# The bias of the layer norm added by VectorE in place of GpSimd, on a rebuilt weight preparation

## The chip, the cores and the metric

The kernel runs on one NeuronCore of one Trainium2 chip. The metric is the device time of one execution in microseconds, from the first to the last instruction with what lies around it.

## The reference, cut to what matters

The input x has 128 × 32 tokens of 512 features. With LN a layer norm, aq an activation quantized to 8 bits by its row's largest magnitude, tq a weight quantized to three values by the mean magnitude of the matrix, and wq a weight quantized to 8 bits by row:

```
w_eff = fake_quant(weight + delta, codebook, exp(scale_log)) + delta       # delta = lora_B @ lora_A / 2
y     = x @ w_eff.T
n     = (y - mean(y)) * rsqrt(var(y) + 1e-5) * ln_w + ln_b                 # + ln_b is the bias of this case
q,k,v = aq(n) @ tq(Wq|Wk|Wv).T ;  rope ; softmax attention over sequences of 32
x1    = x + aq(attention) @ tq(Wo).T
z     = rms_norm(x1 @ W.T + 2 * routed_lora(x1)) * rmsnorm_weight          # top 2 of 8 experts
h     = silu(aq(z) @ wq(Wg).T) * (aq(z) @ wq(Wu).T)                        # 1376 wide
out   = x1 + aq(h) @ wq(Wd).T
```

## The kernel before, in words

The work has a preparation, done once, and a loop over 32 tiles of 128 tokens.

**The preparation** (all line numbers are those of the profile). SyncE issues the loads in the order constants (L272), the two LoRA factors (L273, L274), the condition weight (L275), the weights of the projections (L276, L277), two chunks of gate and up rows (L285), the second projection (L290 to L294); the later chunks wait until VectorE has finished `w_eff` (L295). TensorE makes delta (L859) and spreads scales over the partitions by multiplying a scaled identity with ones (L868, twice: once with the inverse scales, once with the scales). VectorE does nearly all the rest in one chain: delta out of PSUM (L585), weight + delta (L588), times the inverse scale (L591), the second scaled identity (L593), the code book comparison (L594 to L602), quant - norm + norm (L637, L638), times the scale (L641), plus delta (L643), the row means of `w_eff` and their subtraction (L646 to L649, so that the norm needs no mean later), the ternary weights of q, k, v and o in three passes (L664, L667, L670), the rotation tables (L674, L675), and the language bias (L680 to L682).

Then come 11 chunks of gate and up rows (128 rows, the last 96), in three buffers: load, largest magnitude and its inverse on VectorE (L689 to L699), scaling and rounding on ScalarE (L425), conversion to bf16 on GpSimd (L349), eight transposes on TensorE (L881), two evictions on ScalarE (L432). The four chunks of the down weight go the same way (L689, L462, L349, L897, L455). L711 makes the scaled identity of the row scales, 14 matmuls spread them (L904), VectorE evicts them (L721), and only then does TensorE start the first tile (L924).

**The loop.** Four tiles are in flight, one per slot s = 0 to 3, each in another of the 34 stages of `STAGES`; eight tiles go through each slot. The order of all stages over the four slots is one list written out by hand (`TURNS`, L208), and every engine follows this same list for its own part: each engine's queue is in order, and a stage that waits holds up what is behind it on that engine. The stages around the change are, for slot s:

- `cond`: TensorE multiplies the tile with `w_eff` (L924). `norm`: ScalarE squares and sums (L474); GpSimd makes the inverse root (L364, L366).
- `norm_g`: VectorE multiplies by the inverse root and ln_g, out of PSUM into `work` (L730); GpSimd adds ln_b (L369).
- `norm_round`: VectorE takes the largest magnitude (L733) and two small steps (L735, L737); ScalarE scales and rounds (L477).
- `y_T`: TensorE turns the tile (L912, a helper's line), ScalarE evicts (L480). `qkv`: TensorE (L933, L935), then VectorE applies the rotation (L746 to L748); `rope`: GpSimd adds the two halves (L372). `qk_T`: TensorE (L940, L912), GpSimd spreads the keys (L375).
- `out`: GpSimd adds the residual (L398), SyncE stores and loads the next tile.

In the list, `norm_round` comes a few stages after `norm_g` of the same slot: `(0,cond) (1,out) (0,norm) (2,gate_up1) (0,norm_g) (3,h_T) ... (1,cond) (0,norm_round) ... (1,norm_g) (0,qkv) (2,h_T) (3,out) (0,rope) (1,norm_round) (2,down) (1,y_T) (0,qk_T) (1,qkv)`. Later in a round come `(3,norm_g) ... (3,norm_round) (2,norm_g) (0,att) (1,scores) (3,y_T) (0,att_T) (2,norm_round) (1,softmax) (3,qkv) (1,prob_T) (2,y_T) (3,rope) (0,o) (2,qkv) (1,pv0)`.

Of the kernel before, what the change touches and what calls it, by code (L numbers as in the profile page):

```python
# [5 lines left out]
def adaln_attn_ffn_kernel(nc, d):  # L6
# [10 lines left out]
    NT, P, D = d["x_tok"].shape  # L17
# [28 lines left out]
    with ctx:  # L46
# [10 lines left out]
        consts = sb("consts", [P, d["consts"].shape[1]])  # L57
# [7 lines left out]
        mask_k, _, _ = const(G), const(HALF), const(NB * P)  # L65
# [24 lines left out]
        col_s = sb("col_s", [P, 2 * FC + KC])  # L90

# [5 lines left out]
        xt = [sb(f"xt{s}", [P, D]) for s in range(SLOTS)]  # L97
        work = [sb(f"work{s}", [P, D]) for s in range(SLOTS)]
# [4 lines left out]
        def carve(t, sizes):  # L103
# [96 lines left out]
        y_rstd, y_b, z_rstd = phase("rstd_pool", 2, 1, 2)  # L200
# [43 lines left out]
        BUFS = 3  # L244
        rows_end = 5 * KD + KC * (2 * D + 2 * KV)
        gu_f = [area_all[:, rows_end + b * 2 * D:rows_end + (b + 1) * 2 * D] for b in range(2)] + [quant[:, 0:2 * D]]
        gu_b = [x1[b][:, :].bitcast(bf16) for b in range(BUFS)]
        F2 = F + F % 2
        d_f = [t[:, b * F2:b * F2 + F] for t in (area_all, att_w) for b in range(2)]
        d_b = [area_all[:, 2 * F2 + b * F2 // 2:2 * F2 + (b + 1) * F2 // 2].bitcast(bf16)[:, 0:F] for b in range(2)]  # L250
        NCH = 2 * FC + KC
        scale_diag = area_all[:, 4 * KD - NCH * P:4 * KD]
        f_col, f_rec = [[sb(f"f_{w}{b}", [P, 2]) for b in range(BUFS)] for w in ("col", "rec")]
        pool_tick = sb("pool_tick", [P, BUFS])
# [9 lines left out]

        row_parts = [(gate_s, lo, hi) for lo, hi in FCH] + [(up_s, lo, hi) for lo, hi in FCH] + [(down_s, 0, D)]
# [3 lines left out]

        @block.sync  # L270
        def _(sp):
            sp.dma_start(consts[:, :], d["consts"]).then_inc(ld["consts"], 16)  # L272
            sp.dma_start(loraA, d["lora_A"]).then_inc(ld["lora"], 16)  # L273
            sp.dma_start(loraB, d["lora_B"]).then_inc(ld["lora"], 16)  # L274
            sp.dma_start(wg, d["w_cond"].rearrange("p g o -> p (g o)")).then_inc(ld["w"], 16)  # L275
            sp.dma_start(qkv_w, d["w_qkv"].rearrange("p c o -> p (c o)")).then_inc(ld["qkv"], 16)  # L276
            sp.dma_start(o_w, d["w_o"].rearrange("p c o -> p (c o)")).then_inc(ld["o"], 16)  # L277


            def load_rows(i, b, n):  # L280
                c = BUFS * i + b
                if not isinstance(i, int) or i:
                    sp.wait_ge(f_bf, c - 2)
                for j, name in enumerate(("ffn_wg", "ffn_wu")):
                    sp.dma_start(gu_f[b][0:n, j * D:(j + 1) * D],  # L285
                                 d[name][bass.ds(c, 1), 0:n, :].rearrange("a p n -> (a p) n")).then_inc(ld_f[b], 16)

            load_rows(0, 0, P)
            load_rows(0, 1, P)
# [5 lines left out]
            sp.wait_ge(w_eff_ready, 1)  # L295
            load_rows(0, 2, P)
            with sp.Fori(1, FC // BUFS) as i:
                for b in range(BUFS):
                    load_rows(i, b, P)
            load_rows(FC // BUFS, 0, P)  # L300
            load_rows(FC // BUFS, 1, FL)
            sp.wait_ge(cast_ready, 1)
            for c in range(KC):
                sp.dma_start(d_f[c], d["ffn_wd"][c]).then_inc(ld_d[c], 16)
# [13 lines left out]
            sp.wait_ge(delta_mm, 1)  # L318
            rounds(stage)
# [5 lines left out]
        def _(pool):  # L325
# [17 lines left out]
            def to_bf(c, b, dst, src, back=BUFS):  # L343
                pool.wait_ge(f_round, c + 1)
                if not isinstance(c, int) or c >= back:
                    pool.wait_ge(f_T, c - back + 1)
                if not isinstance(c, int):
                    nc.gpsimd.tensor_tensor(pool_tick[:, b:b + 1], neg_half[:, :], neg_half[:, :], ALU.add)
                nc.gpsimd.tensor_scalar(dst, src, 1.0, -MAGIC, ALU.mult, ALU.add).then_inc(f_bf, 1)  # L349

            for b in range(BUFS):
                to_bf(b, b, gu_b[b], gu_f[b])
            with pool.Fori(1, FC // BUFS) as i:
                for b in range(BUFS):
                    to_bf(BUFS * i + b, b, gu_b[b], gu_f[b])
            to_bf(FC - 2, 0, gu_b[0], gu_f[0])
            to_bf(FC - 1, 1, gu_b[1][0:FL, :], gu_f[1][0:FL, :])
            for c in range(KC):
                to_bf(FC + c, c % 2, d_b[c % 2], d_f[c], 2)

            def stage(s, k, it):
# [5 lines left out]
                if k == "norm_g":  # L367
                    pool.wait_ge(y_step.sem[s], y_step.done(it, 1))
                    nc.gpsimd.tensor_tensor(work[s][:, :], work[s][:, :], ln_b[:, :], ALU.add).then_inc(y_b.sem[s], 1)  # L369
# [34 lines left out]
        def _(act):  # L404
            A = nc.scalar.activation

            act.wait_ge(ld["qkv"], 16)
# [13 lines left out]
            def round_gu(c, b, n):  # L421
                act.wait_ge(f_scale, c + 1)
                for j in range(2):
                    r = gu_f[b][0:n, j * D:(j + 1) * D]
                    last = A(r, r, ACT.Copy, scale=f_rec[b][0:n, j:j + 1], bias=MAGIC)  # L425
                last.then_inc(f_round, 1)

            def out_gu(c, b, n):
                act.wait_ge(f_T, c + 1)
                for j, w in enumerate((w_gate, w_up)):  # L430
                    src = psum[2 * b + j][:, 0:256].bitcast(bf16).rearrange("p (k n) -> p k n", k=KC)[:, :, 0:n]
                    last = A(w[:, :, bass.ds(c * P, n)], src, ACT.Copy)  # L432
                last.then_inc(f_ev, 1)

            round_gu(0, 0, P)
            act.wait_ge(abs_sum, 4)
            for b in range(1, BUFS):
                round_gu(b, b, P)
                out_gu(b - 1, b - 1, P)
            with act.Fori(1, FC // BUFS) as i:  # L440
                for b in range(BUFS):
                    round_gu(BUFS * i + b, b, P)
                    out_gu(BUFS * i + (b - 1), (b - 1) % BUFS, P)
            round_gu(FC - 2, 0, P)
            out_gu(FC - 3, BUFS - 1, P)
            round_gu(FC - 1, 1, FL)
            out_gu(FC - 2, 0, P)

            def out_down(c):
                act.wait_ge(f_T, FC + c + 1)  # L450
                for q in range(3):
# [4 lines left out]
                    if full < m:  # L456
                        last = A(w_down[0:FL, FC - 1, c * P:(c + 1) * P], src[0:FL, full, :], ACT.Copy)
# [649 lines left out]
```

## Time and profile before

| what | us |
|---|---|
| median of 3 runs | 959.3 (957.78 to 960.17) |
| the profiled execution: its own time | 960.4 |
| its span, first to last instruction | 958.6 |
| preparation, up to the first matmul of the loop | 120.0 |
| one round of four tiles in the middle of the loop | 102.9 |

The profile is of one execution. Its span lies 1.8 us under the execution's own time, and that time 1.1 us over the median. "Busy" counts the time in which an engine runs an instruction; what stands in brackets behind a row of the timeline is the idle time of the engine before it and what ended that. In the view of windows the columns are the window, its length, the busy time of PE, PEld, DVE, ACT and POOL with their instructions, the granted TensorE clock, the busy share of the DMA engines, and GB/s.

### The profile page before, as it was taken

To read this page: it belongs to the slowest core of one execution; us is meant where nothing else is said; L and a number is where in the kernel's file an instruction comes from. 1 tells how busy PE (TensorE), PEld (TensorE's weight loads), DVE (VectorE), ACT (ScalarE), POOL (GpSimd) and SP (SyncE) were. 2 spreads that over 40 slices of the span, in tenths; PEclk is the share of its full clock that TensorE was granted. 3 is DMA by queue.
4 is the path that set the end of the run, shared out by engine and by line. 5 is a ranking of instruction groups with operands and counts; after the bars stand their busy time and mean duration, and the time that the engine had idled before them with its cause. 6 is when DMAs were issued, how large, how long until landed. Compare 5 with 4: busy or idle time off the path is not lost.

```text
span 958.6 us, 19640 instructions
## 1 busy us (share of the span) xinstructions
PE 815.6 (85%) x7717; PEld 444.5 (46%) x7789; DVE 733.5 (77%) x1698; ACT 506.4 (53%) x1001; POOL 494.0 (52%) x517
## 2 busy tenths in 40 slices
PE   5203578999899989999899989998999999998995
PEld 1102335554455445544555455444554455445552
DVE  4897439886888778877977698867877788779874
ACT  2027525565556555654656555655555465555563
POOL 3014234467536753576437743574367635764375
PEclk9755589999999999999999999999999999999998
DMA  9017200001100220012000210011001200130001
GB/s 329 27 54 247 97 1 2 1 1 66 67 2 1 67 67 2 1 46 88 2 2 20 81 35 1 1 67 67 2 1 66 67 2 1 34 99 2 2 4 41
DMA packets 20394, 42.32 MB, mean 44 GB/s; under 512 B 2720, under 2 KB 3264, under 8 KB 19792
## 3 DMA queue, kind: packets, MB, share of 16 engines
q1 hardware_dynamic: 19968, 40.21, 12.1%
q8 instruction: 61, 1.00, 0.4%
q0 software_dynamic: 336, 0.88, 0.4%
q14 instruction: 29, 0.24, 0.1%
HBM read 32.69 MB, written 8.39 MB: 43 GB/s over the span
## 4 chain that ended last, share of the span: by engine, by line
PE 60%; DVE 18%; ACT 9%; POOL 5%; issue 4%; DMA 3%; SPq 0%; POOLq 0%; DVEq 0%; ACTq 0%
PE bank L992 11%; PE bank L924 10%; PE bank L1009 9%; PE bank L912 5%; PE bank L1025 5%; PE bank L969 4%; PE bank L989 3%; PE bank L998 3%; PE bank L950 2%; ACT area L538 2%; PE bank L981 2%; DVE area L830 2%; DMA xT<-in_x_T 2%; DVE area L826 1%; ACT area L541 1%
## 5 line engine op out<-in xcount | busy, mean ns | idle before, releaser
L391 POOL TENSOR_TENSOR area<-area,up_s 128x512 f32<-128x512 f32 (+1 forms) x96 | 111.2, 1162 | 118.4 <-DVE area L826 118.0
L395 POOL TENSOR_TENSOR area<-area 128x512 f32<-128x512 f32 (+1 forms) x96 | 111.0, 1160 | 21.2 <-DVE area L830 17.4
L924 PE MATMUL bank<-w_eff,xT 128*128 128x512 f32 x256 | 115.9, 599 | 2.6 <-DMA xT<-in_x_T 1.7
L992 PE MATMUL bank<-w_c,area 128*128 128x512 f32 x256 | 115.1, 592 | 0.0
L538 ACT ACTIVATE area<-area,small 128x512 f32<-128x512 f32 (+1 forms) x96 | 64.9, 676 | 73.7 <-DVE area L826 73.7
L1009 PE MATMUL bank<-w_up,work_bf 128*128 128x512 bf16 (+1 forms) x376 | 89.9, 357 | 4.2 <-DVE area L830 3.5
L1009 PE MATMUL bank<-w_gate,work_bf 128*128 128x512 bf16 (+1 forms) x360 | 85.0, 356 | 6.4 <-ACT work_bf L534 5.5
L830 DVE SCALAR_TENSOR_TENSOR area<-area,bank 128x512 f32<-128x512 f32 (+1 forms) x96 | 60.5, 630 | 32.8 <-ACT area L538 32.8
L1025 PE MATMUL bank<-w_down,area 128*128 128x512 bf16 (+1 forms) x344 | 80.9, 384 | 5.1 <-ACT area L547 4.7
L826 DVE TENSOR_TENSOR area<-bank,gate_s 128x512 f32<-128x512 f32 (+1 forms) x96 | 60.2, 627 | 31.3 <-PE bank L1009 31.1
L372 POOL TENSOR_TENSOR area<-area 128x640 f32<-128x640 f32 x32 | 49.4, 1543 | 54.7 <-DVE area L748 54.7
L924 PEld LDWEIGHTS bank<-w_eff,xT 128*128 128x128 f32 x256 | 47.1, 190 | 58.6 <-issue 48.6
L541 ACT ACTIVATE area<-area,small 128x1376 f32<-128x1376 f32 x32 | 46.2, 1443 | 45.6 <-DVE small L846 45.6
L992 PEld LDWEIGHTS bank<-w_c,area 128*128 128x128 f32 x256 | 46.4, 190 | 45.8 <-issue 45.8
L375 POOL TENSOR_TENSOR area<-area,mask_h 128x512 f32<-128x512 f32 x32 | 33.3, 1039 | 61.3 <-ACT area L492 61.3
L1009 PEld LDWEIGHTS bank<-w_up,work_bf 128*128 128x128 bf16 x384 | 35.6, 98 | 46.7 <-DVE area L830 13.4
L507 ACT ACTIVATE work<-work,small 128x512 f32<-128x512 f32 x32 | 23.1, 722 | 63.3 <-DVE small L785 63.3
L1025 PEld LDWEIGHTS bank<-w_down,area 128*128 128x128 bf16 (+1 forms) x352 | 33.7, 99 | 44.7 <-ACT area L547 6.0
L369 POOL TENSOR_TENSOR work<-work,ln_b 128x512 f32<-128x512 f32 x32 | 40.8, 1274 | 26.3 <-DVE work L730 26.3
L1009 PEld LDWEIGHTS bank<-w_gate,work_bf 128*128 128x128 bf16 x384 | 34.2, 98 | 39.9 <-issue 10.1
L881 PE MATMUL bank<-ident_bf,x 128*128 128x128 bf16 (+1 forms) x88 | 11.1, 308 | 45.1 <-POOL x L349 45.1
L499 ACT ACTIVATE area<-area 128x512 f32<-128x512 f32 x64 | 38.3, 626 | 19.7 <-DVE area L753 19.7
(191 smaller groups left out, 1865.3 us busy)
## 6 DMA issues: line engine op xcount, KB each, us to landing
xT<-in_x_T SPq DMA_DIRECT2D x32, 256.0 KB, 2.8
xt<-in_x_tok SPq DMA_DIRECT2D x32, 256.0 KB, 3.0
out<-work SPq DMA_DIRECT2D x32, 256.0 KB, 2.0
area<-in_ffn_wd SPq DMA_DIRECT2D x4, 688.0 KB, 7.4
area<-in_ffn_wg SPq DMA_DIRECT2D x10, 256.0 KB, 2.6
area<-in_ffn_wu SPq DMA_DIRECT2D x10, 256.0 KB, 2.9
area<-in_w_qkv SPq DMA_DIRECT2D x1, 1536.0 KB, 15.2
consts<-in_consts SPq DMA_DIRECT2D x1, 1034.0 KB, 5.2
```

What stands on the lines that cost most here:

```text
L372: nc.gpsimd.tensor_tensor(rope_c[s], rope_c[s], rope_s[s], ALU.add).then_inc(qk.sem[s], 1)
L391: nc.gpsimd.tensor_tensor(hid_u[s][:, lo:hi], hid_g[s][:, lo:hi], up_s[:, lo:hi], ALU.mult).then_inc(hid_ok.sem[s], 1)
L395: nc.gpsimd.tensor_tensor(hid_u[s][:, lo:hi], hid_u[s][:, lo:hi], hid_t[s][:, lo:hi], ALU.mult).then_inc(hid_ok.sem[s], 1)
L538: A(hid_t[s][:, lo:hi], hid_g[s][:, lo:hi], ACT.Tanh, scale=steps[s][:, 11:12]).then_inc(gu_tanh.sem[s], 1)
L541: A(hid_g[s], hid_u[s], ACT.Copy, scale=q_scale[s][:, 3:4], bias=MAGIC + OFF).then_inc(hq.sem[s], 1)
L826: V.tensor_tensor(hid_g[s][:, lo:hi], B[0][:, 0:hi - lo], gate_s[:, lo:hi], ALU.mult).then_inc(gu_sc.sem[s], 1)
L830: V.scalar_tensor_tensor(hid_t[s][:, lo:hi], hid_t[s][:, lo:hi], 1.0, B[1][:, 0:hi - lo], ALU.add, ALU.mult).then_inc(gu_sc.sem[s], 1)
L912: last = TR(dst[:, i * P:(i + 1) * P], src[:, i * P:(i + 1) * P], idn)
L924: last = MM(B[1][:, :], xT[s][:, c, :], w_eff[:, c, :], start=c == 0, stop=c == KC - 1)
L992: MM(B[0][:, :], x1T[s][:, c, :], w_c2[:, c, 0:D], start=c == 0, stop=False)
L1009: last = MM(B[j][:, 0:hi - lo], work_bf[s][:, c, :], wt[:, c, lo:hi], start=c == 0, stop=c == KC - 1)
L1025: last = MM(B[0][:, :], hid_bf[s][0:n, f, :], w_down[0:n, f, :], start=f == 0, stop=f == FC - 1)
```

## The change

Two parts. In the loop, `ln_b` is added by VectorE at the head of `norm_round`, no longer by GpSimd in `norm_g`; the semaphore y_b is now VectorE's own.

```diff
                 if k == "norm_g":                                   # gpsimd
-                    pool.wait_ge(y_step.sem[s], y_step.done(it, 1))
-                    nc.gpsimd.tensor_tensor(work[s][:, :], work[s][:, :], ln_b[:, :], ALU.add).then_inc(y_b.sem[s], 1)
                 if k == "norm_round":                               # vector
+                    dve.wait_ge(y_step.sem[s], y_step.done(it, 1))
+                    V.tensor_tensor(w[:, :], w[:, :], ln_b[:, :], ALU.add).then_inc(y_b.sem[s], 1)
                     dve.wait_ge(y_b.sem[s], y_b.done(it))
                     V.tensor_reduce(sm[:, 1:2], w[:, :], AX.X, ALU.max, apply_absolute_value=True)...
```

The preparation is rebuilt. Loads on SyncE: the LoRA factors go first, the constants without 516 columns that nothing uses, four chunks of rows at once (the buffers are now the tiles' own `xt` and `work`), and later chunks wait for the transposes of the chunk four before:

```diff
-            sp.dma_start(consts[:, :], d["consts"]).then_inc(ld["consts"], 16)
             sp.dma_start(loraA, d["lora_A"]).then_inc(ld["lora"], 16)
             sp.dma_start(loraB, d["lora_B"]).then_inc(ld["lora"], 16)
+            sp.dma_start(consts[:, 0:head], d["consts"][:, 0:head]).then_inc(ld["consts"], 16)
+            sp.dma_start(consts[:, head:], d["consts"][:, head + skip:]).then_inc(ld["consts"], 16)
...
+                if c >= BUFS:                                       # BUFS = 4, was 3
+                    sp.wait_ge(f_T, c - BUFS + 1)
...
+                q = c - (FC - KC)
+                if q >= 0:
+                    sp.wait_ge(w_eff_mid, 1) if q < 2 else sp.wait_ge(cast_ready, 4)
+                    sp.dma_start(d_f[q], d["ffn_wd"][q]).then_inc(ld_d[q], 16)
...
             sp.wait_ge(delta_mm, 1)
+            sp.wait_ge(f_T, FC)
             rounds(stage)
```

(The two waits of `q` are an if and an else in the code.) GpSimd takes the second scaled identity, two passes of the ternary weights, the scaling and rounding of all chunks and the subtraction of the row means; its conversion to bf16 is gone, since the rounding constant now leaves the integer in the low half of each word and TensorE transposes that half:

```diff
+            nc.gpsimd.tensor_tensor(diag2..., rows(ident, KC * KC), cols(sl[:, 0:KC * KC], P), ALU.mult).then_inc(diag2_ok, 1)
+            pool.wait_ge(ste_ok, 1)
+            for j, (src, _) in enumerate(ternary):
+                pool.wait_ge(tern_scale, j + 1)
+                nc.gpsimd.tensor_scalar(src, src, 1.0, MAGIC, ALU.min, ALU.add).then_inc(tern_round, 1)
+            for j, (src, dst) in enumerate(ternary):
+                pool.wait_ge(tern_round, j + 1)
+                nc.gpsimd.tensor_scalar(dst, src, MAGIC - 1.0, -MAGIC, ALU.max, ALU.add).then_inc(cast_ready, 1)
+            for c, n in enumerate(gu_rows):
+                pool.wait_ge(f_scale, c + 1)
+                for j in range(2):
+                    r = gu_f[c % BUFS][0:n, j * D:(j + 1) * D]
+                    last = nc.gpsimd.tensor_scalar(r, r, rec_s[0:n, j * FC + c:j * FC + c + 1], MAGIC + OFF, ALU.mult, ALU.add)
+                last.then_inc(f_round, 1)
             for c in range(KC):
+                pool.wait_ge(f_scale, FC + c + 1)
+                nc.gpsimd.tensor_scalar(d_f[c], d_f[c], rec_s[...], MAGIC + OFF, ALU.mult, ALU.add).then_inc(f_round, 1)
+                if c == 0:
+                    pool.wait_ge(w_mean_ok, 4)
+                    for i in range(KC):
+                        last = nc.gpsimd.tensor_scalar(w_eff[:, i, :], w_eff[:, i, :], w_mean[:, i:i + 1], 1.0, ALU.add, ALU.mult)
+                    last.then_inc(w_eff_ready, 1)
```

ScalarE takes delta out of PSUM, the first pass of the ternary weights, the tables and the row means, no longer scales the chunks, and evicts six of the seven row-scale parts between the chunks of the down weight:

```diff
+            for c in range(KC):
+                A(delta[:, c * D:(c + 1) * D], psum[c][:, :], ACT.Copy, scale=0.5).then_inc(delta_ok, 1)
...
+            act.wait_ge(w_stats, 1)
+            for j, (src, _) in enumerate(ternary):
+                A(src, src, ACT.Copy, scale=wrecip[:, j:j + 1]).then_inc(tern_scale, 1)
+            for tab in (cos_t, sin_t): ...
+            act.wait_ge(w_eff_mid, 1)
+            for c in range(KC):
+                A(norm[:, c * D:(c + 1) * D], w_eff[:, c, :], ACT.Copy, scale=-1.0 / D, accum_out=w_mean[:, c:c + 1]).then_inc(w_mean_ok, 1)
```

VectorE keeps the code book chain and the magnitudes; weight + delta is one instruction per 512 columns out of PSUM:

```diff
             for c in range(KC):
-                last = V.tensor_scalar(delta[:, c * D:(c + 1) * D], psum[c][:, :], 0.5, None, ALU.mult)
-            step(V.tensor_tensor(wg, wg, delta, ALU.add))
+                dve.wait_ge(delta_ok, c + 1)
+                part = wg[:, c * D:(c + 1) * D]
+                last = V.scalar_tensor_tensor(part, psum[c][:, :], 0.5, part, ALU.mult, ALU.add)
...
-            V.tensor_tensor(diag3, rows(ident, KC * KC), cols(sl[:, 0:KC * KC], P), ALU.mult).then_inc(diag_ok, 1)
...
             V.tensor_tensor(w_eff.rearrange("p c o -> p (c o)"), quant, delta, ALU.add).then_inc(w_eff_mid, 1)
-            (row means, their subtraction, the ternary weights in three passes, the tables: all of L646 to L675 but L655 and L657)
+            for c, n in enumerate(gu_rows):
+                dve.wait_ge(ld_f[c % BUFS], 32 * (c // BUFS + 1))
+                scales(c, ..., gu_cols[0:n, :, c], gu_recs[0:n, :, c])
```

TensorE's matmuls are the same in number; the seven row-scale parts now go two by two behind the transposes of each chunk of the down weight, in banks 3 and 7, and the last behind all of them.

## Rows read from the trace of the kernel before

**Rows 1.** The page, busy time by engine over the whole span
```profile
PE 815.6 (85%) x7717; PEld 444.5 (46%) x7789; DVE 733.5 (77%) x1698; ACT 506.4 (53%) x1001; POOL 494.0 (52%) x517
```

**Rows 2.** Windows: the preparation, and one round in the middle of the loop
```profile
0.00:120.00 120.00, 43.15 (x173) 23.76 (x173) 83.33 (x130) 43.19 (x73) 27.00 (x37) 0.66 0.43 150
...
440.00:543.00 103.00, 96.22 (x947) 52.40 (x954) 81.35 (x197) 57.88 (x116) 58.36 (x60) 1.00 0.10 32
```

**Rows 3.** Timeline, first 64 us: start us, us, engine, line; in brackets idle before
```profile
9.54 7.19 PE L859 MATMUL bank<-xT 64*128 64x512 f32 x8 [9.54 <-DMA xT<-in_lora_B]
...
10.47 2.29 DVE L575 TENSOR_TENSOR area<-consts,sl 128x2048 f32<-128x2048 f32 x1
...
22.47 2.48 DVE L591 TENSOR_TENSOR area<-area,bank 128x512 f32<-128x512 f32 x4 [0.81 <-PE bank L868]
...
24.99 2.29 DVE L593 TENSOR_TENSOR area<-consts,sl 128x2048 f32<-128x2048 f32 x1
...
44.38 2.29 DVE L643 TENSOR_TENSOR w_eff<-area 128x2048 f32<-128x2048 f32 x1
...
63.34 1.22 DVE L689 TENSOR_REDUCE f_col<-area 128x2 f32<-128x1024 f32 x1
```

**Rows 4.** Timeline, 70 to 124 us: row chunks, row scales, the first tile's start
```profile
70.95 1.22 DVE L689 TENSOR_REDUCE f_col<-area 128x2 f32<-128x1024 f32 x1 [1.56 <-DMA area<-in_ffn_wu]
...
74.29 1.04 POOL L349 TENSOR_SCALAR x<-area 128x1024 bf16<-128x1024 f32 x1
...
74.55 0.81 DVE L691 TENSOR_SCALAR f_col<-f_col 128x2 f32<-128x2 f32 x1
...
89.64 1.22 DVE L689 TENSOR_REDUCE f_col<-area 96x2 f32<-96x1024 f32 x1 [0.96 <-DMA area<-in_ffn_wu]
...
91.43 3.09 DVE L711 TENSOR_TENSOR area<-consts,col_s 128x2816 f32<-128x2816 f32 x1
...
92.78 2.64 POOL L349 TENSOR_SCALAR x<-area 96x1024 bf16<-96x1024 f32 x1 [1.67 <-ACT area L425]
...
101.98 0.67 DVE L718 TENSOR_TENSOR area<-consts,col_s 128x512 f32<-128x512 f32 x1
...
110.75 8.48 PE L904 MATMUL bank<-area,consts 128*128 128x512 f32 x14 [1.61 <-ACT w_down L457]
...
120.02 4.56 PE L924 MATMUL bank<-w_eff,xT 128*128 128x512 f32 x10 [0.78 <-DVE down_s L721]
```

**Rows 5.** Page, part 5: the bias on GpSimd; busy, mean ns, idle before
```profile
L369 POOL TENSOR_TENSOR work<-work,ln_b 128x512 f32<-128x512 f32 x32 | 40.8, 1274 | 26.3 <-DVE work L730 26.3
```

**Rows 6.** Timeline around one bias of slot 1 (norm_round of 1), all engines
```profile
440.70 1.27 POOL L369 TENSOR_TENSOR work<-work,ln_b 128x512 f32<-128x512 f32 x1 [2.51 <-DVE work L730]
...
442.37 0.68 DVE L733 TENSOR_REDUCE small<-work 128x1 f32<-128x512 f32 x1
...
443.16 1.53 POOL L372 TENSOR_TENSOR area<-area 128x640 f32<-128x640 f32 x1
...
443.46 0.72 ACT L477 ACTIVATE work<-work,small 128x512 f32<-128x512 f32 x1 [0.46 <-DVE small L737]
...
444.24 0.40 PE L912 MATMUL bank<-ident_bf,work 128*128 128x128 bf16 x4
...
444.75 0.33 PE L940 MATMUL bank<-consts,area 128*128 128x128 f32 x1
```

**Rows 7.** Chain of waits around norm_round of slot 2: start us, us, what
```profile
461.88 0.60 DVE small L733
...
465.88 1.22 DVE area L765 x2
...
467.14 0.67 PE bank L969 x32
```

**Rows 8.** Timeline: VectorE around the bias of slots 3 and 0
```profile
457.65 0.75 DVE L730 SCALAR_TENSOR_TENSOR work<-bank,small,ln_g 128x512 f32<-128x512 f32 x1 [1.11 <-POOL small L366]
...
536.34 0.69 DVE L733 TENSOR_REDUCE small<-work 128x1 f32<-128x512 f32 x1 [0.70 <-POOL work L369]
```

More of the change, by code:

```diff
@@ L351, in _ @@
[L351 to L357, printed above, removed]
-            for c in range(KC):
-                to_bf(FC + c, c % 2, d_b[c % 2], d_f[c], 2)
+            pool.wait_ge(ld["consts"], 32)
+            pool.wait_ge(prep, 2)
@@ L436, in _ @@
[L436 to L447, printed above, removed]
@@ L449, in out_down, with out_rows @@
-            def out_down(c):
+            def out_rows(r):
+                dst, lo, hi = row_parts[r]
+                act.wait_ge(row_mm, r + 1)
+                A(dst[:, lo:hi], psum[ROW_BANKS[r % 2]][:, 0:hi - lo], ACT.Copy, scale=0.5 if dst is gate_s else 1.0).then_inc(row_ev, 1)
+            for c in range(KC):
                 act.wait_ge(f_T, FC + c + 1)
@@ L643, in _ @@
             V.tensor_tensor(w_eff.rearrange("p c o -> p (c o)"), quant, delta, ALU.add).then_inc(w_eff_mid, 1)
-            dve.wait_ge(w_eff_mid, 1)
-            step(V.tensor_reduce(w_mean[:, :], w_eff[:, :, :], AX.X, ALU.add))
-            step(V.tensor_scalar(w_mean[:, :], w_mean[:, :], 1.0 / D, None, ALU.mult))
-            for c in range(KC):
-                last = V.tensor_scalar(w_eff[:, c, :], w_eff[:, c, :], w_mean[:, c:c + 1], None, ALU.subtract)
-            last.then_inc(w_eff_ready, 1)
@@ L860, in _ @@
             last.then_inc(delta_mm, 1)
-            dg = diag
-            for n in range(2):
-                pe.wait_ge(diag_ok, n + 1)
-                if n:
-                    pe.wait_ge(near_col, 1)
-                    TR(psum[0][0:1, 0:P], cell[:, 1:2], ident).then_inc(near_row, 1)
-                for g in range(KC):
-                    last = MM(psum[4 + g][:, :], ones, dg[:, g * D:(g + 1) * D], start=True, stop=True)
-                last.then_inc(bc_mm, 1)
+            pe.wait_ge(diag_ok, 1)
@@ L870, in _ @@
+            for g in range(KC):
+                last = MM(psum[4 + g][:, :], ones, diag[:, g * D:(g + 1) * D], start=True, stop=True)
+            last.then_inc(bc_mm, 1)
+            pe.wait_ge(norm_ok, 1)
+            pe.wait_ge(diag2_ok, 1)
+            for g in range(KC):
+                last = MM(psum[4 + g][:, :], ones, diag2[:, g * D:(g + 1) * D], start=True, stop=True)
+            last.then_inc(bc_mm, 1)
             pe.wait_ge(abs_sum, 4)
             MM(psum[3][:, 0:4], ones, wabs[:, :], start=True, stop=True).then_inc(abs_tot, 1)
+            pe.wait_ge(near_col, 1)
```

251 lines of the change are left out of this document (109 added, 142 removed).

## The prediction

> **What bounds the kernel now.** The page's busy times come first [rows 1]: TensorE is busy for 85% of the span and VectorE for 77%, GpSimd for about half. That is a mean over two unlike stages, so the view of windows is next [rows 2]. In the 120 us of the preparation TensorE is busy for 43 us and VectorE for 83; in a round of the loop TensorE is busy for 96 of 103 us, VectorE for 81, GpSimd for 58. The loop is bound by TensorE, with some 7 us of stalls in a round, and each of those is a place where another engine is late. The preparation is one chain, mostly on VectorE. Then I read the timeline of the preparation [rows 3, 4], and for the bias the timeline and the chain of waits at each of its four places in a round [rows 6 to 8]. About 0.3% (3 us) is what a measurement of this kernel can tell from no change.
>
> **The preparation, step by step.**
>
> *Up to the product with the inverse scales.* It begins at 22.47 [rows 3], held by TensorE: the delta matmuls start at 9.54, when the second LoRA factor lands behind the constants, take 7.19, and the first scaled identity, ready at 10.47 + 2.29 = 12.8, waits for them. Now the factors are loaded first. Their landing is bounded by today's 9.5 and by nothing better than some 4 us (a start at about 1 and the 3 us of an undisturbed load, an estimate); I take 5.0. Delta then ends at 12.2, the identity's eight matmuls run from 12.8 and take about 5.7 (16.7 to 22.4 before), so the product starts at 18.5: a gain of 4.0, between 0 and 5. Weight + delta is now four instructions out of PSUM, 2.5 by the row of the product, which has the same shape; the 2.3 of the separate addition are gone. It hides beside these matmuls if the condition weight has landed by 14 to 15 us; if not, it eats the gain from its end on.
>
> *From there to `w_eff`.* The second scaled identity, 2.29 in the row at 24.99 [rows 3], leaves VectorE for GpSimd, which is idle there. Its copy of the identity and the four weight means move in, 0.6 together. `w_eff` was complete at 44.38 + 2.29 = 46.7 and is now at 46.7 - 4.0 - 2.3 + 0.6 = 41.0.
>
> *Ternary weights, tables, means.* VectorE spent 46.7 to 63.3 on them [rows 3]; all of these 16.6 us leave it. ScalarE's pass over 5120 elements per partition costs at most 0.72 per 512 [rows 6], 7.2 us, and starts before 30; GpSimd's passes begin only with `ste_ok`, at about 36.0. GpSimd converts 1024 elements in 1.04 [rows 4], so two passes of 5120 cost 10.4. But the same rows show the two engines shutting each other out. GpSimd's conversion at 92.78 took 2.64 in place of 1.04 and ended 0.9 after VectorE's L711, a product with two inputs in SBUF, had ended; and VectorE's tiny L691 at 74.55 took 0.81 and ended with the conversion of 74.29. So the last addition of `w_eff` (2.29) costs GpSimd its own length once: it is free for the chunks at 36.0 + 10.4 + 2.3 = 48.8. VectorE has by then taken the scales of the four chunks loaded in advance.
>
> *Eleven chunks of gate and up rows.* Before, VectorE's pace over the last seven was (89.64 - 70.95) / 7 = 2.67 [rows 4], three buffers in a ring of 8.0 us. The new ring has no scaling on ScalarE (1024 elements at 0.72 per 512 [rows 6], 1.4 less), two tiny instructions fewer (0.2), but holds the buffer through the eight transposes (about 1.0 more): 7.4 in all, over four buffers. Chunk 0 is scaled and turned by 48.8 + 2.2 = 51.0 (1.1 on GpSimd, 1.1 on TensorE), chunk 4 at 58.4, chunk 8 at 65.8, the last two 1.65 apart (VectorE's 1.22 and two small steps): 69.1.
>
> *Down weight and row scales.* L711's successor starts at 68.7, behind the first magnitude of the down weight; before it was 91.43. From there to the first tile it took 120.02 - 91.43 = 28.6 [rows 4]. Of this the seven row-scale parts (8.48) and their last eviction (0.8) were a tail by themselves, now they lie between the transposes: 19.3, and the first tile starts at 88.0. Against this, GpSimd is shut out for the 3.09 of L711 with the first chunk in hand, and subtracts the means of `w_eff` there (2048 elements, 2.1); the parts may not hide fully. In favour, ScalarE scales nothing any more. I take 88.0, with 84 and 95 as bounds. **The preparation gains 32.0**, between 25 and 36. Tiles are now loaded only after the last gate chunk, at about 69, some 19 us before they are wanted, so these DMAs on SyncE's queue cost nothing; if the chunks drag, they still stay 15 us behind the last need.
>
> **The bias.** GpSimd loses 1.27 per tile [rows 5]. VectorE gains one addition with both inputs in SBUF, 0.67 for 512 columns by the row at 101.98 [rows 4], plus 0.03 until the dependent reduction: 0.70, 32 times, 22.4 us of work. What counts is where it stands, place by place in a round:
>
> - Slot 1 [rows 6]: the reduction at 442.37 did not wait, the bias having been done at 441.97. Now it is 0.70 later; ScalarE had waited for it (0.46), and the turn on TensorE at 444.24 came as ScalarE ended. It moves by 0.70, and with it all that follows on TensorE. GpSimd without the bias takes the residual of slot 3 early and can start the rotation's sum, which stood at 443.16, at once; but that only brings forward the key's transpose at 444.75, which stands behind the delayed turn. Cost 0.70.
> - Slot 3 [rows 8]: before the next VectorE step, at 457.65, it was idle for 1.11, waiting for an inverse root that hangs on TensorE. The addition fits in. Cost 0.
> - Slot 2 [rows 7]: the reduction at 461.88 is itself on the chain, which stays on VectorE until the transposes of 465.88 let TensorE go on at 467.14. Cost 0.70.
> - Slot 0 [rows 8]: VectorE had waited 0.70 for GpSimd's bias and now spends 0.70 on its own. Cost 0, even where the addition first waits for a GpSimd instruction, since TensorE is then in a matmul of the condition.
>
> That is 1.4 per round, 11.2 in eight rounds; the first round starts with a single tile, whose chain has the bias on GpSimd in it, and gains 1.27 - 0.70 = 0.6. **The loop loses 10.6.** Bounds: 0 if all is absorbed, 22.4 if nothing is.
>
> The two engines' exclusion bears on this, too. The Trainium skill's page "SBUF — State Buffer", under "SBUF: two separate sides", says that a VectorE instruction with two SBUF inputs and a GpSimd instruction that reads SBUF take an exclusive lock, and whoever starts first keeps it to its end. The two rows of rows 4 agree. Applied by that rule, the sum stands if VectorE starts first at slot 1; the other order is the first rival.
>
> **The sum.** Against the profiled execution's own 960.4: 960.4 - 32.0 + 10.6 = 939.0. That execution lies 1.1 over the median of the runs, so I forecast 938 for the median.
>
> **Rivals.**
>
> 1. *The addition is shut out by GpSimd at slot 1.* The rotation's sum takes 1.53 and becomes ready at the moment at which VectorE comes to the addition, 442.4 [rows 6]. If GpSimd starts first, the addition waits 1.5 and TensorE's turn is 2.2 late, not 0.7: 8 × 1.5 = 12 more, 950. For it: the same engine's tiny instruction did wait so [rows 4]. Against: the addition is in order behind the rotation on its own engine and needs no signal, while GpSimd waits for one. Chance 0.14.
> 2. *The addition costs nothing.* TensorE's stalls of 7 us in a round could take it in, and GpSimd's relief brings transposes and loads forward: 938 - 10.6 = 927. Against: both costs lie on TensorE's own order. Chance 0.15.
> 3. *The preparation hardly gains, as GpSimd becomes its bound, and the kernel is slower.* The new GpSimd instructions (a factor per partition, float32 out) are not in this trace. If they run at the pace of its two-input ones, 1.27 per 512 [rows 5], and not 1.04 per 1024 [rows 4], its 29,000 elements per partition after 36.0 cost 72 us in place of 30. Then the ternary passes end near 64, the chunks (2.5 each) at 92, the down weight near 113, the first tile starts near 117: 960.4 - 3 + 10.6 = 968. It decides from about 2.3 ns per element on, where the gain falls under 10.6. Against: the one GpSimd row of the same kind is at 1.02. Chance 0.08.
> 4. *The preparation gains about 20*, as the ring of chunks is slower than 7.4 (the down weight's loads now come between the last chunks' loads) or the row scales do not hide: 950. Chance 0.13.
>
> **How the numbers follow.** The forecast has 0.50, its own range 931 to 946. The range takes in rivals 1, 2 and 4 and leaves out 3 and the far tails: 924 to 954. Faster: all but rival 3 and a thin tail, 0.89; within 0.3%: 0.03; slower: 0.08.
>
> **What would show it.** The first matmul of the loop at 88 (84 to 95), `w_eff` complete near 41, VectorE in a window of the preparation far below 83 us. GpSimd's scalings at about 0.5 to 0.6 per 512. In the loop a round of 104.3 in place of 102.9, VectorE at 84 us in it, GpSimd at 53; TensorE waiting some 0.7 more for ScalarE's rounding at slot 1 and for VectorE's transposes; the addition at 0.67, and not at 2. A round at 103 would make rival 2 right, one near 106 rival 1; a first tile after 100 would make the chain of the preparation wrong.

## The result and the profile after

The changed kernel takes 968.7 us (median of 4 runs, 965.1 to 970.6), the kernel before 958.5: the ratio is 1.0088, with a 95% interval of 1.0063 to 1.0112. It is slower by about 9 us, where 938 had been forecast. The profiled execution took 966.8, with a span of 965.0. The four runs lie in two pairs, 965.1 and 966.8 at a mean granted TensorE clock of 0.956 of full speed, and 970.6 twice at 0.950; the profile is of the faster pair.

First the same views of the page and of the windows as before [rows 1, 2]; in the windows the columns are the window, its length, and the busy time of PE, PEld, DVE, ACT and POOL.

```profile
PE 809.8 (84%) x7717; PEld 441.6 (46%) x7789; DVE 751.4 (78%) x1689; ACT 501.6 (52%) x1001; POOL 509.8 (53%) x503
```

```profile
0.00:120.00 120.00, 43.30 (x181) 23.06 (x182) 75.38 (x89) 38.76 (x73) 73.67 (x55) 0.67 0.42 148
440.00:543.00 103.00, 94.77 (x939) 51.63 (x946) 83.89 (x199) 56.85 (x116) 54.34 (x56) 1.00 0.10 32
```

In the preparation GpSimd went from 27 us busy to 74. VectorE went only from 83 to 75, although 16.6 us of its work had left, so some of its remaining instructions must have become longer. In the loop VectorE gained 2.5 us in the window and GpSimd lost 4.0, as the change says.

The timeline of the preparation shows where the time went (start us, us, engine, line):

```profile
5.29 7.19 PE L832 MATMUL bank<-xT 64*128 64x512 f32 x8 [5.29 <-DMA xT<-in_lora_B]
...
9.42 3.61 POOL L354 TENSOR_TENSOR w_down<-consts,sl 128x2048 f32<-128x2048 f32 x1 [0.56 <-DVE sl L580]
9.60 5.58 DVE L584 TENSOR_TENSOR area<-consts,sl 128x2048 f32<-128x2048 f32 x1
...
21.35 2.48 DVE L601 TENSOR_TENSOR area<-area,bank 128x512 f32<-128x512 f32 x4 [2.75 <-PE bank L836]
...
38.52 17.93 POOL L360 TENSOR_SCALAR area<-area 128x2048 f32<-128x2048 f32 x4 [25.49 <-DVE area L654]
40.97 4.21 DVE L660 TENSOR_TENSOR w_eff<-area 128x2048 f32<-128x2048 f32 x1
...
49.47 7.00 DVE L669 TENSOR_SCALAR col_s<-col_s 128x2 f32<-128x2 f32 x1
...
56.53 11.08 POOL L363 TENSOR_SCALAR w_qkv<-area 128x2048 bf16<-128x2048 f32 x3
...
67.69 7.08 POOL L363 TENSOR_SCALAR w_o<-area 128x2048 bf16<-128x2048 f32 x1
...
80.77 1.22 DVE L667 TENSOR_REDUCE col_s<-xw 128x2 f32<-128x1024 f32 x1 [16.93 <-DMA xw<-in_ffn_wu]
```

The factors landed at 5.29, and delta was done at 12.5, nearly as foretold. But GpSimd's second identity (L354) and VectorE's first (L584) ran into each other, and VectorE's took 5.58 in place of 2.29. Then GpSimd's two ternary passes (L360, L363) took 36.2 us for 10240 elements per partition, 3.5 ns per element, against the 1.02 that the forecast had put on them. VectorE's L669, two elements wide and 0.17 by itself, was shut out for 7.00 by one of them. That did not lengthen the preparation: VectorE had the scales of the first four chunks done at 63.8, and then stood idle for 16.93 until chunk 4 had landed, whose buffer came free only after GpSimd had scaled chunk 0 and TensorE had turned it. GpSimd was free for the chunks at 74.8, not at 48.8.

```profile
97.73 1.22 DVE L667 TENSOR_REDUCE col_s<-xw 96x2 f32<-96x1024 f32 x1 [3.03 <-DMA xw<-in_ffn_wu]
...
101.15 3.07 DVE L684 TENSOR_TENSOR area<-consts,col_s 128x2816 f32<-128x2816 f32 x1
101.33 4.18 POOL L373 TENSOR_SCALAR area<-area,rec_s 128x1376 f32<-128x1376 f32 x1 [0.53 <-DVE rec_s L671]
...
116.85 7.11 PE L904 MATMUL bank<-w_eff,xT 128*128 128x512 f32 x16 [0.90 <-ACT w_down L471]
```

The last chunk waited 3.03 for its load, and the identity of the row scales, L711's successor, started at 101.15 against 91.43 before [rows 4]. From there the rest took 15.7 in place of 28.6. So the first tile started at 116.85, 3.2 us earlier than before. The loop took 965.0 - 116.85 = 848.2 in place of 958.6 - 120.0 = 838.6: 9.6 us more.

In the loop, the place of slot 1 [rows 6] after the change:

```profile
439.94 1.27 POOL L414 TENSOR_TENSOR xw<-xw,x 128x512 f32<-128x512 f32 x1 [1.85 <-DVE xw L822]
...
442.26 0.69 DVE L704 TENSOR_TENSOR xw<-xw,ln_b 128x512 f32<-128x512 f32 x1
...
442.43 1.91 POOL L388 TENSOR_TENSOR area<-area 128x640 f32<-128x640 f32 x1 [1.22 <-DVE area L721]
442.98 0.69 DVE L706 TENSOR_REDUCE small<-xw 128x1 f32<-128x512 f32 x1
...
444.09 0.72 ACT L485 ACTIVATE xw<-xw,small 128x512 f32<-128x512 f32 x1 [1.19 <-DVE small L710]
...
444.87 0.40 PE L892 MATMUL bank<-ident_bf,xw 128*128 128x128 bf16 x4 [0.71 <-ACT xw L485]
445.10 0.28 PE L920 MATMUL bank<-consts,area 128*128 128x128 f32 x1
```

TensorE, which had gone on without a gap before, now waits 0.71 for ScalarE's rounding. VectorE's addition (L704) started first, at 442.26, and GpSimd's rotation sum (L388), started at 442.43, took 1.91 in place of 1.53: it was the one shut out. Slot 0, in the timeline of GpSimd and in that of VectorE:

```profile
432.28 1.27 POOL L411 TENSOR_TENSOR area<-area 128x512 f32<-128x512 f32 x1 [0.20 <-DVE area L803]
```

```profile
432.55 1.55 DVE L704 TENSOR_TENSOR xw<-xw,ln_b 128x512 f32<-128x512 f32 x1
434.13 0.69 DVE L706 TENSOR_REDUCE small<-xw 128x1 f32<-128x512 f32 x1
```

Here GpSimd started first and held VectorE off until 433.55; the addition then ran its 0.6 and ended at 434.10. The Trainium skill's rule in "SBUF — State Buffer", "SBUF: two separate sides" (whoever starts first keeps the shared port, the other blocks fully) agrees with both places. It does not fit every row of the preparation. The first instruction of GpSimd's pass alone stands so in the timeline:

```profile
38.52 7.10 POOL L360 TENSOR_SCALAR area<-area 128x2048 f32<-128x2048 f32 x1 [25.49 <-DVE area L654]
```

It ends at 45.62, and VectorE's last addition of `w_eff` (L660), which started inside it at 40.97, took 4.21 in place of 2.29 but ended at 45.18, before it. So VectorE was held up there, but not to the end of GpSimd's instruction; why is open.

The chain of waits at slot 2 [rows 7]:

```profile
462.17 0.61 DVE xw L704
...
466.89 1.22 DVE area L738 x2
...
468.16 0.67 PE bank L949 x32
```

The addition now stands on the chain itself, ahead of the reduction.

### The profile page after: what moved, and what is told of

It is laid out like the page before. It is cut to its first block, busy times and chain, and to the rows that moved or that the text cites. A ratio compares the mean times of both kernels' runs of the same rounds, so it can differ in the third digit from the quotient of the medians.

```text
span 965.0 us, 19508 instructions
## 1 busy us (share of the span) xinstructions
PE 809.8 (84%) x7717; PEld 441.6 (46%) x7789; DVE 751.4 (78%) x1689; ACT 501.6 (52%) x1001; POOL 509.8 (53%) x503
## 3 DMA queue, kind: packets, MB, share of 16 engines
q8 instruction: 62, 1.02, 0.5%
## 4 chain that ended last, share of the span: by engine, by line
PE 53%; DVE 22%; ACT 9%; POOL 8%; issue 4%; DMA 3%; SPq 0%; POOLq 0%; DVEq 0%
PE bank L972 11%; PE bank L989 9%; PE bank L904 8%; PE bank L892 5%; PE bank L949 4%; PE bank L969 3%; PE bank L1005 3%; PE bank L978 3%; PE bank L930 2%; ACT area L546 2%; PE bank L961 2%; POOL area L360 2%; DVE area L719 2%; DVE area L803 2%; DVE area L799 1%
## 5 line engine op out<-in xcount | busy, mean ns | idle before, releaser
L407 POOL TENSOR_TENSOR area<-area,up_s 128x512 f32<-128x512 f32 (+1 forms) x96 | 114.8, 1199 | 118.4 <-DVE area L799 118.0
L388 POOL TENSOR_TENSOR area<-area 128x640 f32<-128x640 f32 x32 | 52.3, 1634 | 79.8 <-DVE area L721 79.8
L858 PE MATMUL bank<-ident_bf,xw 128*128 128x128 bf16 (+1 forms) x88 | 11.1, 307 | 58.9 <-POOL xw L369 58.9
L892 PE MATMUL bank<-ident_bf,xw 128*128 128x128 bf16 x384 | 36.5, 221 | 24.2 <-ACT xw L485 18.1
L515 ACT ACTIVATE xw<-xw,small 128x512 f32<-128x512 f32 x32 | 23.1, 723 | 63.4 <-DVE small L758 63.4
L414 POOL TENSOR_TENSOR xw<-xw,x 128x512 f32<-128x512 f32 x32 | 40.8, 1274 | 28.1 <-DVE xw L822 28.1
## 6 DMA issues: line engine op xcount, KB each, us to landing
area<-in_w_cond SPq DMA_DIRECT2D x1, 1024.0 KB, 10.4
```

The source lines that it names most:

```text
L388: nc.gpsimd.tensor_tensor(rope_c[s], rope_c[s], rope_s[s], ALU.add).then_inc(qk.sem[s], 1)
L407: nc.gpsimd.tensor_tensor(hid_u[s][:, lo:hi], hid_g[s][:, lo:hi], up_s[:, lo:hi], ALU.mult).then_inc(hid_ok.sem[s], 1)
L892: last = TR(dst[:, i * P:(i + 1) * P], src[:, i * P:(i + 1) * P], idn)
```

## The experiments

Each set was timed beside the kernel before on the same chip, and the ratios are to it. The four kernels of the slots ran on another chip than the other experiments.

**The bias back on GpSimd, the rebuilt preparation kept.**

```diff
 norm_round (vector)
-                    V.tensor_tensor(w[:, :], w[:, :], ln_b[:, :], ALU.add).then_inc(y_b.sem[s], 1)
 norm_g (gpsimd)
+                    nc.gpsimd.tensor_tensor(work[s][:, :], work[s][:, :], ln_b[:, :], ALU.add).then_inc(y_b.sem[s], 1)
```

> The changed kernel with one part undone: GpSimd adds ln_b in norm_g again, the rebuilt preparation stays. Theory (the loop pays 1.4 us a round for the bias on VectorE, the preparation gains only the 3 us by which the first tile starts earlier, 116.85 against 120.02): the first tile still near 117, a round back at 102.9, a median about 10 under the changed kernel's 968.7, so 955 to 959, not slower than before. Rival (the bias is harmless and something of the rebuilt preparation, such as tiles that share one buffer, slows the loop): a round stays at 104.3 and the median at 966 or above.

Measured: 958.6 us, ratio 0.999 (0.998 to 1.000). The first tile starts at 117.05 and the span is 955.1, so the loop takes 838.1, as it did before the change. The rebuilt preparation leaves the loop alone and by itself gains next to nothing.

**The bias alone on VectorE, the old preparation kept** (the same edit the other way round, on the kernel before).

> The kernel before with the bias alone moved to VectorE, the preparation untouched. Theory (place by place: 0.70 at slots 1 and 2, nothing at 0 and 3): 10.6 more than before, 967 to 971, ratio about 1.011. Rival (the bias costs nothing): within 0.3% of before. Rival (nothing is absorbed, 32 times 0.70): 22 more, 980.

Measured: 969.9 us, ratio 1.0109 (1.0092 to 1.0125), which is the 10.6 us of the prediction. Both rivals fall.

**The bias slot by slot**, four kernels, each the changed kernel with one condition:

```diff
+                if k == "norm_g" and s not in (1, 2):               # gpsimd: waits and adds ln_b as before
+                    if s in (1, 2):     # (0, 3) ; (1,) ; (2,): these on VectorE, the other slots on GpSimd
                         V.tensor_tensor(w[:, :], w[:, :], ln_b[:, :], ALU.add).then_inc(y_b.sem[s], 1)
```

> The changed kernel with the bias on VectorE for slots 1 and 2 alone; GpSimd adds it for slots 0 and 3. Theory (the whole cost lies at slots 1 and 2, 0.70 each per round): as the changed kernel or up to 1 more, 968 to 970, ratio about 1.010. Rival (VectorE's total work decides, each addition costs its share): half of the 10 us, 963 to 965.

> The changed kernel with the bias on VectorE for slots 0 and 3 alone; GpSimd adds it for slots 1 and 2. Theory: no cost at slot 3 (idle time takes it in) nor at slot 0 (GpSimd's bias had been waited for as long, and TensorE is in a long matmul), a gain of 0.6 in the first round: 957 to 960, as with the bias on GpSimd throughout. Rival (VectorE's total work decides): 963 to 965.

> The changed kernel with the bias on VectorE for slot 1 alone. Theory: 0.70 a round, 5.6 in all, 963 to 966. Rival (at slot 1 GpSimd's relief, the rotation's sum starting earlier, gives the 0.7 back): 958 to 960.

> The changed kernel with the bias on VectorE for slot 2 alone. Theory: the reduction behind it is on the chain of waits, 0.70 a round, 5.6 in all, 963 to 966. Rival (a stall of TensorE further on takes it in): 958 to 960.

| bias on VectorE for slots | median us | ratio to before | 95% interval |
|---|---|---|---|
| none | 958.6 | 0.9990 | 0.9981 to 1.0000 |
| 0 and 3 | 957.3 | 0.9966 | 0.9953 to 0.9980 |
| 1 | 963.5 | 1.0040 | 1.0027 to 1.0054 |
| 2 | 964.9 | 1.0059 | 1.0043 to 1.0074 |
| 1 and 2 | 971.0 | 1.0112 | 1.0096 to 1.0129 |
| all four | 968.7 | 1.0088 | 1.0063 to 1.0112 |

The rows "none" and "all four" come from other sets of runs than the four between them, "none" from another chip. By the differences of the ratios, times 960, slots 1 and 2 cost 4.8 and 6.6 us against none, 11.7 together, give or take 1.6 to 1.8 each by their intervals. Slots 0 and 3 cost nothing. That they look a little better on VectorE than on GpSimd rests on two sets and is not shown. A price per addition, by VectorE's total work, is refuted: it would give 0 and 3 the same loss as 1 and 2.

The traces tell the price of each place more sharply. A round can be measured from slot 0's multiplication in `norm_g` (VectorE, L704 in these three kernels) to the next one. The third round, in the kernels with none, with slot 1 and with slot 2 on VectorE:

```profile
326.24 0.75 DVE L704 SCALAR_TENSOR_TENSOR xw<-bank,small,ln_g 128x512 f32<-128x512 f32 x1
...
428.05 0.75 DVE L704 SCALAR_TENSOR_TENSOR xw<-bank,small,ln_g 128x512 f32<-128x512 f32 x1
```

```profile
327.73 0.75 DVE L704 SCALAR_TENSOR_TENSOR xw<-bank,small,ln_g 128x512 f32<-128x512 f32 x1
...
430.23 0.75 DVE L704 SCALAR_TENSOR_TENSOR xw<-bank,small,ln_g 128x512 f32<-128x512 f32 x1
```

```profile
328.16 0.75 DVE L704 SCALAR_TENSOR_TENSOR xw<-bank,small,ln_g 128x512 f32<-128x512 f32 x1
...
430.68 0.75 DVE L704 SCALAR_TENSOR_TENSOR xw<-bank,small,ln_g 128x512 f32<-128x512 f32 x1
```

That is 101.8, 102.5 and 102.5 us. The same for the shortest round of each profiled execution, the sum of the six rounds from the second to the seventh, and the stretch from the first tile's start to the second round:

| bias on VectorE for slots | shortest round | six rounds | first tile to second round | granted clock, 125 to 230 us |
|---|---|---|---|---|
| none | 101.8 | 612.9 | 106.7 | 0.97 |
| 0 and 3 | 101.8 | 613.0 | 106.2 | 0.97 |
| 1 | 102.5 | 617.9 | 107.3 | 0.97 |
| 2 | 102.5 | 618.2 | 108.7 | 0.93 |
| 1 and 2 | 103.2 | 622.1 | 109.2 | 0.93 |
| all four | 103.3 | 622.5 | 106.3 | 0.98 |

In the shortest rounds slot 1 and slot 2 cost 0.7 us each and slots 0 and 3 nothing, as forecast. That slot 2 looks dearer than slot 1 in the medians, and "1 and 2" dearer than all four, goes with the stretch ahead of the six rounds, in which these two profiled executions were granted less of TensorE's clock (with slot 2 it was 0.50, the lower level of 1.2 GHz, from 126 to 136 us, where with none it was 0.72). No run here separates that from the change.

**The ternary passes without clamping.** This kernel leaves out the limits of the ternary weights, so it does not compute the reference; it serves for the time alone.

```diff
-                nc.gpsimd.tensor_scalar(src, src, 1.0, MAGIC, ALU.min, ALU.add)
+                nc.gpsimd.tensor_scalar(src, src, 1.0, MAGIC, ALU.mult, ALU.add)
-                nc.gpsimd.tensor_scalar(dst, src, MAGIC - 1.0, -MAGIC, ALU.max, ALU.add)
+                nc.gpsimd.tensor_scalar(dst, src, 1.0, -MAGIC, ALU.mult, ALU.add)
```

> The changed kernel, with GpSimd's two ternary passes doing a multiplication by 1 in place of the minimum with 1 and of the maximum with MAGIC - 1: the clamping of the ternary weights is left out, same sizes, same count. Theory (on GpSimd a minimum or maximum costs some 3.5 ns per element where multiply and add cost 1.0 to 1.3): the passes take 11 to 14 us in place of 36, they end near 52, the first tile starts near 95, and the median is near 947. Rival (the passes are slow for their size, their three-dimensional operands or VectorE's exclusion): no change, 968.

Measured: 943.9 us, ratio 0.984 (0.982 to 0.986). Timeline of this kernel:

```profile
39.13 6.96 POOL L360 TENSOR_SCALAR area<-area 128x2048 f32<-128x2048 f32 x4 [25.90 <-DVE area L654]
...
46.06 3.06 POOL L363 TENSOR_SCALAR w_qkv<-area 128x2048 bf16<-128x2048 f32 x3
...
49.09 1.89 POOL L363 TENSOR_SCALAR w_o<-area 128x2048 bf16<-128x2048 f32 x1
```

The second pass runs at 4.95 for 5120 elements, 0.97 ns each; the first takes 2.0 more, as it is shut out by VectorE's last addition of `w_eff` (2.29), which the prediction had counted. The first tile starts at 93.2, 23.6 earlier. Size, shape and exclusion are not the cause.

**Single GpSimd instructions**, in two kernels, at the head of its queue while VectorE has next to nothing to do (one instruction of 0.16 us in each kernel); all 128x512, float32 unless said.

```diff
+            nc.gpsimd.tensor_scalar(x1[1][:, :], x1[0][:, :], 1.0, MAGIC, ALU.min, ALU.add).then_inc(probe, 1)
+            nc.gpsimd.tensor_scalar(x1[2][:, :], x1[0][:, :], 1.0, -MAGIC, ALU.max, ALU.add).then_inc(probe, 1)
...
```

> The changed kernel with eleven GpSimd instructions of 128x512 put at the head of its queue, when VectorE does nothing; their results are thrown away. Theory: minimum and maximum forms take near 1.8 us each (3.5 ns per element), into float32 and into bf16 alike; multiply and add, add and add, or multiply alone near 0.55 to 0.7; the two-input multiplication 1.27. Rival (size or exclusion): all single-input forms take 0.55 to 0.7. All later work is some 15 us late, which says nothing.

Timeline of the first one, in program order: minimum-add, maximum-add, multiply-add, minimum-maximum, multiply-minimum, add-add, then into bf16 maximum-add and multiply-add, then minimum alone, multiply alone, and the two-input multiplication.

```profile
1.35 1.93 POOL L339 TENSOR_SCALAR x<-x 128x512 f32<-128x512 f32 x1
3.25 1.92 POOL L340 TENSOR_SCALAR x<-x 128x512 f32<-128x512 f32 x1
5.14 0.62 POOL L341 TENSOR_SCALAR x<-x 128x512 f32<-128x512 f32 x1
5.84 0.61 POOL L342 TENSOR_SCALAR w_gate<-x 128x512 f32<-128x512 f32 x1
6.54 1.96 POOL L343 TENSOR_SCALAR w_gate<-x 128x512 f32<-128x512 f32 x1
8.48 1.93 POOL L344 TENSOR_SCALAR w_gate<-x 128x512 f32<-128x512 f32 x1
10.38 1.91 POOL L345 TENSOR_SCALAR work_bf<-x 128x512 bf16<-128x512 f32 x1
12.27 0.61 POOL L346 TENSOR_SCALAR work_bf<-x 128x512 bf16<-128x512 f32 x1
12.85 1.49 POOL L347 TENSOR_SCALAR w_gate<-x 128x512 f32<-128x512 f32 x1
14.31 1.49 POOL L348 TENSOR_SCALAR w_gate<-x 128x512 f32<-128x512 f32 x1
15.78 1.03 POOL L349 TENSOR_TENSOR w_down<-x 128x512 f32<-128x512 f32 x1
```

My theory that a minimum or a maximum is slow fell: minimum with maximum takes 0.61, while add with add takes 1.93 and a multiplication alone 1.49. What decides is the pair.

> The changed kernel with GpSimd instructions of 128x512 at the head of its queue, results thrown away: add-multiply, multiply-multiply, maximum-minimum, subtract-multiply, multiply-maximum, add-maximum, multiply-subtract, maximum-multiply, and then three of 128x2048: minimum-add, multiply-add, minimum-maximum. Theory (some pairs have a fast path of about 1.2 ns per element, all others cost 3.7): add-multiply fast (the subtraction of the means took 0.68), the other pairs unknown; at 2048 minimum-add near 7.2, the other two near 2.1. Rival (the values or the size decide): multiply-add at 2048 is slow as well.

Measured: add-multiply 0.62 and multiply-multiply 0.62; maximum-minimum, subtract-multiply, multiply-maximum, add-maximum, multiply-subtract and maximum-multiply 1.91 to 1.94. At 2048 columns:

```profile
15.76 7.09 POOL L350 TENSOR_SCALAR w_gate<-w_down 128x2048 f32<-128x2048 f32 x1
22.93 1.90 POOL L352 TENSOR_SCALAR w_gate<-w_down 128x2048 f32<-128x2048 f32 x1
24.91 1.89 POOL L354 TENSOR_SCALAR w_gate<-w_down 128x2048 f32<-128x2048 f32 x1
```

These are minimum-add, multiply-add and minimum-maximum. Between 512 and 2048 columns the slow kind costs (7.09 - 1.93) / 1536 = 3.36 ns per element, the fast one (1.90 - 0.62) / 1536 = 0.83.

**The same three steps in fast pairs.**

```diff
-                A(src, src, ACT.Copy, scale=wrecip[:, j:j + 1])
+                A(src, src, ACT.Copy, scale=wrecip[:, j:j + 1], bias=MAGIC)
-                nc.gpsimd.tensor_scalar(src, src, 1.0, MAGIC, ALU.min, ALU.add)
+                nc.gpsimd.tensor_scalar(src, src, MAGIC + 1.0, MAGIC - 1.0, ALU.min, ALU.max)
-                nc.gpsimd.tensor_scalar(dst, src, MAGIC - 1.0, -MAGIC, ALU.max, ALU.add)
+                nc.gpsimd.tensor_scalar(dst, src, 1.0, -MAGIC, ALU.mult, ALU.add)
```

> The changed kernel, with the same three steps of the ternary weights dealt out in other pairs of operations: ScalarE multiplies and adds MAGIC in one, GpSimd does minimum and maximum (MAGIC + 1, MAGIC - 1) in one instruction and multiplies by 1 and adds -MAGIC in the other. Theory (the pair of operations decides, as in the run of single forms: minimum with maximum 0.61 us and multiply with add 0.62, minimum with add 1.93): the two passes take 12 to 14 us in place of 36, the first tile starts near 93, the median is 942 to 947. Rival (any minimum or maximum is slow on operands of this size and shape): the first of the two passes stays at 18 us and the median is near 956.

Measured: 943.6 us, ratio 0.985 (0.982 to 0.987). The passes take 7.19 and 4.98, and the first tile starts at 91.2, 25.6 earlier than in the changed kernel. The whole computation is back; it costs what the version without clamping cost.

**Fast pairs, and the bias on GpSimd.**

> As f1, and ln_b added by GpSimd as in the kernel before. Theory (the two effects are independent and add): 10 under f1, 933 to 936, ratio to the kernel before about 0.974. Rival (with the preparation shorter the loop's stalls fall elsewhere, and the bias on VectorE is hidden): within 3 us of f1.

Measured: 932.6 us, ratio 0.973 (0.972 to 0.975), 11 us under the kernel with the bias on VectorE. The two effects add.

**And the second identity later**, so that it no longer meets the first:

```diff
             pool.wait_ge(prep, 2)
+            pool.wait_ge(diag_ok, 1)
```

> As f2, and GpSimd waits with the second scaled identity until VectorE has finished the first (diag_ok). In the changed kernel the two ran into each other: GpSimd started at 9.42 and took 3.61, VectorE's took 5.58 in place of 2.29. Theory (that collision is 3.3 us on the chain of the preparation): the product with the inverse scales starts 3 us earlier, the first tile too, the median is 3 under f2. Rival (the code book values or the load of the condition weight end last there): within 1 us of f2.

Measured: 930.5 us, ratio 0.970 (0.969 to 0.972), the fastest kernel here. Its timeline:

```profile
9.55 2.29 DVE L588 TENSOR_TENSOR area<-consts,sl 128x2048 f32<-128x2048 f32 x1
...
12.01 3.61 POOL L355 TENSOR_TENSOR w_down<-consts,sl 128x2048 f32<-128x2048 f32 x1 [3.20 <-DVE area L588]
...
12.46 3.24 DVE L594 TENSOR_SCALAR cbk<-cbk,cbx 128x128 f32<-128x128 f32 x1
...
18.36 2.48 DVE L605 TENSOR_TENSOR area<-area,bank 128x512 f32<-128x512 f32 x4
```

VectorE's identity is back at 2.29, the product with the inverse scales starts at 18.36 in place of 20.74, and the first tile at 89.5 in place of 91.7. The 2.1 us between the two medians fit (the two ratios make it 3.2), but their intervals touch, so it is the trace that carries this step. The gain was 2.2 and not 3.3: TensorE's matmuls, which start as soon as delta is done, end only at 18.3. And the collision has moved, not gone: GpSimd's identity now shuts out VectorE's scaling of the code book (L594, 3.24 in place of 0.29), and weight + delta ends at 18.2, just under the same mark.

## Why the prediction was wrong, point by point

- *The loop loses 10.6*: right, in the sum and by place. The loop lost 9.6 in the profiled execution, and the bias alone cost a ratio of 1.0109. In the shortest rounds slots 1 and 2 pay 0.7 each, as foretold, and 0 and 3 do not. The addition took 0.63 to 0.69, and 1.55 at slot 0, where it first waits for GpSimd. The first round gained its 0.6 as well: from the first tile to slot 1's first multiplication it took 11.0 with the bias on GpSimd and 10.4 with it on VectorE, on the same preparation.
- *Rival 1*, the addition shut out at slot 1: it did not happen; VectorE started 0.17 ahead, and in all eight rounds it was GpSimd's sum that took 1.91 to 1.92 there in place of 1.53. *Rival 2*, the addition for nothing: refuted by the runs of one slot. *Rival 4*, a slower ring: true in part. Over the last two chunks VectorE waited up to 3.03 for loads, very likely since the down weight's loads are issued between theirs (the last chunk's second load, issued at 89.98, was waited for until 97.73; before, issued at 86.71, until 89.64), and the eleven chunks took 26.3 us from GpSimd's start to L684, not 19.9. But the down weight and the row scales took 15.7, not 19.3, so together they cost 2.8 more.
- *The factors first*: right, 5.29 against 5.0.
- *The second identity on GpSimd "which is idle there"*: wrong. GpSimd was idle, but the port it shares with VectorE was not free; VectorE's identity took 3.3 longer, and the product started at 21.35, not 18.5. The prediction had found the exclusion and applied it to the ternary passes and to the bias, but not here. With what the slow pass took from VectorE's last addition, `w_eff` was complete at 45.2, not near 41.
- *GpSimd's two passes cost 10.4*: this is the step that failed. The price, 1.04 per 1024 from L349 [rows 4], is that of multiply with add; the passes pair minimum with add and maximum with add and cost 3.5 ns per element, 36.2 in all. The 28.9 us by which the first tile missed are 2.5 by which the passes started late (38.5, not 36.0), 23.5 for the passes (36.2, not 12.7 with the 2.3 for the exclusion) and 2.8 behind them. With fast pairs the same kernel has its first tile at 91.2, 25.6 earlier, against 88.0 foretold, and takes 943.6, inside the forecast's range. The 2.3 for the exclusion came with the fast forms (7.19 and 6.96 for a first pass in place of about 5) and not with the slow ones, where VectorE was the one held up.
- *Rival 3* had the right time, 968, the first tile at "near 117", and the right engine, but for another reason. It put all of GpSimd's 29,000 elements at 2.5 ns, for their factor per partition and float32 output; those forms turned out fast (1.36 for 1024 elements, 2.70 for the 2048 of the means), and 10,240 elements at 3.5 ns sufficed: the passes ended at 74.8, not near 64, and from there to the first tile it took 42 us, not 53. That the two errors came out at the same 117 is luck. The forecast had one row of one pair of operations for 38 instructions of four other forms, and its range, which began from that row, left out the bound that the rival had worked out.

## What to carry to other kernels

Price an instruction that is moved to GpSimd by its exact pair of operations: in this kernel multiply-add, add-multiply, multiply-multiply and minimum-maximum took 0.61 to 0.62 us for 128x512 and every other form of one input that was tried 1.49 to 1.96, so a chain of steps is dealt out into fast pairs first. Where two engines share a port, "idle" is not "free": look at both engines' timelines for every instruction that moves. And an addition on an engine that is busy for 81 of 103 us, and not the one that bounds the loop, is priced by its place in the order, not by its length alone: of four equal ones here two cost all of their 0.7 us and two nothing.

## What the runs showed of the hardware

- GpSimd's speed with a tensor and two scalars depends on the pair of operations: for 128x512 and with the same constants multiply-add took 0.62 us and minimum-add 1.93, multiply-multiply 0.62 and multiply-subtract 1.92. Minimum-maximum took 0.61 and maximum-minimum 1.92, but with different constants, so that the order of a pair alone decides is likely and not shown. One operation alone (1.49) is slower than a fast pair. The output type does not matter (0.61 into bf16, 1.91 for the slow pair). Why some pairs are fast stays open.
- The Trainium skill's "GPSIMD Engine Reference", "3.1 Elementwise — side-by-side cycle accounting", puts a body of at most two operations at 1.03 cycles per element, bound by its port; at the 1.2 GHz that it reckons with, that is an estimate of 0.86 ns. The multiply-add runs agree (0.83 ns); for minimum-add the measurement, 3.36 ns, differs and decides.
- A slow GpSimd instruction can stop VectorE, too: VectorE's instruction of two elements per partition, 0.17 us by itself, took 7.00 behind one of 2048 columns. It is not always so: the same line at 46.34, beside a slow GpSimd instruction of 512 columns, took 0.17. These instructions have one input, as L691 has [rows 4], so the exclusion is not confined to VectorE's instructions with two inputs in SBUF, to which the prediction had put it down.
